# A state-space decoder layer on eight cores: du turned before it is split, the last product on VectorE, late mats on ScalarE, the gate by the silu table

### Which function is being tuned?

```python
# x (16, 64, 512); every layer ends with layernorm(x + layer(x))
proj = h @ W_in.T; x, gate = proj[..., :1024], proj[..., 1024:]
x = silu(causal_conv4(x) + conv_b)
ts, Bm, Cm = split(x @ W_x.T, [32, 16, 16]); each rms-normed
dt = softplus(ts @ W_dt.T + b_dt); A = -exp(A_log)
# scan over the 64 tokens, 16 states for each of 1024 channels
state = state * exp(dt[..., None] * A) + (dt * x)[..., None] * Bm[:, None, :]
y = einsum('bdn,bn->bd', state, Cm)
y = (y + x * D) * silu(gate)
out = y @ W_out.T
# linear cross attention: softmax(q) over channels, softmax(k) over tokens,
context = kh @ vh.T; out = context.T @ (qh * DH ** -0.5); out = out @ Wo + bo; normalised, * g * 8
# feed-forward 512 -> 1792 -> 512: silu(gate) * up, then down
```

### Which lines change?

`du` goes to TensorE unsplit: two matmuls against the identity, one for each half of the partitions, put the same turned `du` in both halves; ScalarE copies all of it rounded, and VectorE then overwrites the lower half with the rest (`du_low`). The gate is Silu straight from PSUM, between two table loads, at step 3. The last unit's product is made by VectorE in two halves, and the last three pairs of units, formerly two of them folded, are not folded. The factor `DH ** -0.5` of `mt` goes into the row of ones that gives its denominator; the second sequence's `mt` are written by ScalarE.

```diff
-HALVED = range(2, DUOS - 1)
-GATED = 4
+HALVED = range(2, DUOS - 3)
+GATED, GATES = 4, 3
-PREP = {"pe": {"dt": (-10, 0), "turn": (-5, 4)}, "act": {"soft": (-9, 1), "turn": (-5, 4)},
-        "dve": {"soft": (-9, 1), "du": (-7, 2)}}
+PREP = {"pe": {"dt": (-11, 0), "turn": (-6, 3)}, "act": {"soft": (-10, 1), "turn": (-6, 3)},
+        "dve": {"soft": (-10, 1), "du": (-8, 2), "low": (-5, 3)}}
-            pool.memset(ucat[64:65, :, P:P + 1], 1.0).then_inc(const_done, 1)
+            pool.memset(ucat[64:65, :, P:P + 1], DH ** 0.5).then_inc(const_done, 1)
-                if s >= 1:
+                if 1 <= s < UNITS:
                     products(s - 1)
 # ScalarE: gate_exps and gate_sigmoids go
+            def gates():
+                act.preload_act_table_set("silu_and_others")
+                for h in range(2):
+                    act.wait_ge(gate_full, h + 1)
+                    act.activation(sg[:, 4 * h:4 * h + 4, :], att_ps[h][:, :].rearrange("p (c t) -> p c t", c=4),
+                                   ACT.Silu).then_inc(gate_done, 1)
+                act.preload_act_table_set(LOG_EXP)
-                if s == 1:
-                    gate_sigmoids(0)
-                    gate_exps(1)
-                if s == 3:
-                    gate_sigmoids(1)
+                if s == GATES:
+                    gates()
+            def late_mat(c):
+                j = BC - 1
+                held, free = att_filled(act, f"mat{c}.{j}")
+                act.wait_ge(rz_done, 2 * j + c + 1)
+                for k in range(2):
+                    for r in (0, 64):
+                        ins = act.activation(mt[j][r:r + 64, 2 * c + k, 64 * j:64 * j + 64],
+                                             held[r:r + 64, k * (P + 1) + r:k * (P + 1) + r + 64], ACT.Copy,
+                                             scale=rz[r:r + 64, 2 * c + k:2 * c + k + 1])
+                ins.then_inc(free, 1)
             for t in range(TILES + 7):
...
                 if t < TILES:
                     exp_queries(t)
+                if 1 <= t <= 2:
+                    late_mat(t - 1)
 # VectorE: gate_bound and gate_silu go
+                if e > 0:
+                    dve.wait_ge(du_t_full, e)
                 dve.tensor_tensor(du[:, 0:n, :], dt[:, some, :], xs[:, some, :], ALU.mult).then_inc(du_done, 1)
-                dve.tensor_copy(du_hl[:, 0:n, :, 0, :].bitcast(F32R), by_row).then_inc(du_hi, 1)
-                dve.wait_ge(du_hi, e + 1)
-                dve.tensor_tensor(du_hl[:, 0:n, :, 1, :], by_row, du_hl[:, 0:n, :, 0, :],
-                                  ALU.subtract).then_inc(du_lo, 1)
+            def du_low(e):
+                first, n = DT_PARTS[e]
+                dve.wait_ge(du_t_hi, e + 1)
+                held = du_t[64:P, pair_slot(first // 2), first % 2:first % 2 + n, :, :]
+                dve.tensor_tensor(held, prep_ps[64:P, 0:n * BC * P].rearrange("p (c b d) -> p c b d", c=n, b=BC),
+                                  held.bitcast(F32), ALU.subtract).then_inc(du_t_done, 1)
+            def last_products():
+                u, b = UNITS - 1, BC - 1
+                dve.wait_ge(scan_done, UNITS)
+                dve.wait_ge(prod_used, DUOS - PRING)
+                for some in (slice(0, GN), slice(GN, GH)):
+                    dve.tensor_tensor(prod[:, (DUOS - 1) % PRING, some, b * L:(b + 1) * L], state[:, u % SRING, some, :],
+                                      c_all[:, (NH - 1) * GH + some.start:(NH - 1) * GH + some.stop, b * L:(b + 1) * L],
+                                      ALU.mult).then_inc(last_prod, 1)
             # keys "mat": the reciprocal stays for both sequences, mt for the first alone
-                    dve.wait_ge(rz_done, 2 * j + c + 1)
-                    for r in (0, 64):
-                        ins = dve.scalar_tensor_tensor(... scalar=DH ** -0.5 ...)
+                    if j == 0:
+                        dve.wait_ge(rz_done, c + 1)
+                        for r in (0, 64):
+                            ins = dve.tensor_tensor(...)
             # program order ahead of the loop
             copy_c(0)
+            du_low(0)
             copy_c(1)
...
-            gate_bound(0)
+            du_low(1)
+                if s == UNITS - 1:
+                    last_products()
+                    if name == "low":
+                        du_low(p)
 # TensorE: du_by_token
-                        mm = pe.transpose(prep_ps[:, (2 * c + b) * P:(2 * c + b + 1) * P],
-                                          du_hl[:, c, b, :, :].rearrange("p s l -> p (s l)"), ident[:, :])
+                        for r in (0, L):
+                            mm = pe.matmul(prep_ps[r:r + L, (2 * c + b) * P:(2 * c + b + 1) * P],
+                                           du[:, c, b * L:(b + 1) * L], ident[:, :], start=True, stop=True)
 # TensorE: sum_states
-                pe.wait_ge(prod_done, BC * (q + 1))
+                pe.wait_ge(prod_done, min(BC * (q + 1), UNITS - 1))
                 for n in range(left):
+                    if q == DUOS - 1 and n % GN == 0:
+                        pe.wait_ge(last_prod, n // GN + 1)
```

More of the change, by code:

```diff
@@ L42 @@
 NORM_SCALE = 2.0 ** 20
-EXP_MOST, EXP_TOP = 2.0 ** 120, 80.0
+EXP_TOP = 80.0
 LOG_EXP = "natural_log_exp_and_others"
@@ L147, in decoder @@
         log1 = lb("log1", [P, 2, 2, P])
-        du, du_hl = lb("du", [P, 2, P]), lb("du_hl", [P, 2, BC, 2, L])
+        du = lb("du", [P, 2, P])
         du_t = lb("du_t", [P, 2, 2, BC, P], F32R)
@@ L198, in decoder @@
             sem("b_hi_done"), sem("b_lo_done"), sem("diag_done"), sem("diag_d_done"))
-        gate_full, gate_exp, gate_step, gate_log, gate_sig, gate_done = (
-            sem("gate_full"), sem("gate_exp"), sem("gate_step"), sem("gate_log"), sem("gate_sig"), sem("gate_done"))
+        gate_full, gate_done = sem("gate_full"), sem("gate_done")
         cbc_full, cbc_done = sem("cbc_full"), sem("cbc_done")
[L202 to L206, removed]
+        dt_full, dt_min, dt_exp, dt_log, dt_done, du_done, du_t_full, du_t_hi, du_t_done = (
+            sem("dt_full"), sem("dt_min"), sem("dt_exp"), sem("dt_log"), sem("dt_done"), sem("du_done"),
+            sem("du_t_full"), sem("du_t_hi"), sem("du_t_done"))
+        decay_done, drive_full, scan_done, prod_done, half_done, last_prod, prod_used = (
+            sem("decay_done"), sem("drive_full"), sem("scan_done"), sem("prod_done"), sem("half_done"),
+            sem("last_prod"), sem("prod_used"))
         y_done, out_full = sem("y_done"), sem("out_full")
@@ L483, in du_by_token @@
                                prep_ps[:, 0:n * BC * P].rearrange("p (c b d) -> p c b d", c=n, b=BC),
-                               ACT.Copy).then_inc(du_t_done, 1)
+                               ACT.Copy).then_inc(du_t_hi, 1)
             def decays(s):
@@ L548, in _ @@
             du_by_token(1)
-            gate_exps(0)
             for s in range(UNITS):
@@ L695, in dt_times_x @@
                 dve.wait_ge(dt_done, e + 1)
-                dve.tensor_tensor(du[:, 0:n, :], dt[:, some, :], xs[:, some, :], ALU.mult).then_inc(du_done, 1)
-                dve.wait_ge(du_done, e + 1)
                 if e > 0:
                     dve.wait_ge(du_t_full, e)
-                by_row = du[:, 0:n, :].rearrange("p c (b l) -> p c b l", b=BC)
-                dve.tensor_copy(du_hl[:, 0:n, :, 0, :].bitcast(F32R), by_row).then_inc(du_hi, 1)
-                dve.wait_ge(du_hi, e + 1)
-                dve.tensor_tensor(du_hl[:, 0:n, :, 1, :], by_row, du_hl[:, 0:n, :, 0, :],
-                                  ALU.subtract).then_inc(du_lo, 1)
+                dve.tensor_tensor(du[:, 0:n, :], dt[:, some, :], xs[:, some, :], ALU.mult).then_inc(du_done, 1)
+            def du_low(e):
[4 more added lines that the diff above has]
+                                  held.bitcast(F32), ALU.subtract).then_inc(du_t_done, 1)
             def copy_c(g):
@@ L709, in copy_c @@
                                 c_ps[g % 2][:, :].rearrange("p (n t) -> p n t", n=GN)).then_inc(cbc_done, 1)
[L711 to L720, removed]
             def scan(u):
@@ L762, in keys @@
                     dve.reciprocal(rz[:, 2 * c:2 * c + 2], two[:, :, P:P + 1].squeeze(2)).then_inc(rz_done, 1)
-                    dve.wait_ge(rz_done, 2 * j + c + 1)
-                    for r in (0, 64):
[L765 to L769, removed]
+                    if j == 0:
+                        dve.wait_ge(rz_done, c + 1)
+                        for r in (0, 64):
+                            ins = dve.tensor_tensor(
+                                mt[j][r:r + 64, 2 * c:2 * c + 2, 64 * j:64 * j + 64], two[r:r + 64, :, r:r + 64],
+                                rz[r:r + 64, 2 * c:2 * c + 2].unsqueeze(2).to_broadcast([64, 2, 64]), ALU.mult)
+                        ins.then_inc(free, 1)
             dve.wait_ge(b_full, 1)
@@ L977, in du_by_token @@
                     pe.wait_ge(du_t_done, e)
-                pe.wait_ge(du_lo, e + 1)
```

(6 more changed lines are left out.)

### What does the profiler show before the change?

One profiled execution on the slowest core, in us unless ns is written; L12 is line 12 of the kernel. 1 busy time (PEld: TensorE's weight loads), 2 busy tenths in 40 slices (PEclk: granted clock), 3 DMA queues, 4 the chain that ended last, 5 costly groups with the idle time before them and its releaser, 6 DMA issues.

```text
span 180.9 us, 3015 instructions; the slowest of 8 cores (178.8 to 180.9 us)
## 1 busy us (share of the span) xinstructions
PE 141.6 (78%) x773; PEld 109.3 (60%) x773; DVE 116.1 (64%) x221; ACT 89.0 (49%) x243; POOL 90.8 (50%) x98
## 2 busy tenths in 40 slices
PE   0099875993699528999999967898498978999850
PEld 0099774991688316966766844532178934788740
DVE  0009648768999999589999940249998363355442
ACT  2016644749699717794774600022457735133701
POOL 7904059722379939999999997202447100000000
PEclk9999999699699985899999997899999999999998
DMA  4799999997100200000000000089999900000001
GB/s 111 216 311 355 270 308 321 303 326 166 44 0 0 58 2 4 2 0 0 4 0 0 2 0 0 0 281 257 308 309 362 369 11 0 0 0 4 0 0 58
DMA packets 6752, 21.53 MB, mean 119 GB/s; under 512 B 3248, under 2 KB 3504, under 8 KB 5840
## 3 DMA queue, kind: packets, MB, share of 16 engines
q1 hardware_dynamic: 5152, 10.23, 19.9%
q0 software_dynamic: 864, 11.01, 18.5%
q10 hardware_dynamic: 720, 0.09, 0.3%
HBM read 21.07 MB, written 0.26 MB: 118 GB/s over the span
## 4 chain that ended last, share of the span: by engine, by line
PE 56%; DVE 18%; issue 10%; ACT 6%; DMA 4%; POOL 3%; DVEq 1%; SPq 0%; ACTq 0%; POOLq 0%
PE bank L1241 7%; PE bank L1024 7%; PE bank L1001 6%; DMA win<-in_w_in 4%; PE bank L941 4%; PE bank L1033 4%; PE bank L1091 4%; PE bank L1195 4%; DVE state L728 3%; PE bank L1262 3%; PE bank L1223 2%; PE bank L1173 2%; PE bank L1181 2%; PE bank L961 2%; DVE xs L651 2%
## 5 line engine op out<-in xcount | busy, mean ns | idle before, releaser
L367 POOL TENSOR_TENSOR prod<-state,c_all 128x512 f32<-128x512 f32 x32 | 41.1, 1301 | 11.9 <-DVE state L728 11.9
L496 ACT ACTIVATE decay<-dt,neg_a 128x126 f32<-128x126 f32 x128 | 39.0, 389 | 5.2 <-DVE state L728 4.5
L728 DVE TENSOR_TENSOR_SCAN state<-decay,bank 128x512 f32<-128x512 f32 x32 | 37.9, 1207 | 4.3 <-PE bank L1001 3.0
L1001 PE MATMUL bank<-diag_hi,du_t 128*128 128x512 f32 x32 | 17.0, 530 | 11.2 <-DVE state L728 10.4
L1024 PEld LDWEIGHTS bank<-prod,ident 128*128 128x128 f32 x152 | 20.5, 209 | 5.1 <-issue 4.6
L1024 PE MATMUL bank<-prod,ident 128*128 128x128 f32 x152 | 21.5, 292 | 2.5 <-POOL prod L374 2.5
L374 POOL TENSOR_TENSOR prod<-prod 128x512 f32<-128x512 f32 x13 | 17.3, 1333 | 1.9
L941 PE MATMUL bank<-xt,win 128*128 128x128 f32 x64 | 9.3, 310 | 8.8 <-DMA win<-in_w_in 8.8
L651 DVE SCALAR_TENSOR_TENSOR xs<-bank,cw,xs 128x126 f32<-128x126 f32 (+2 forms) x24 | 6.8, 342 | 14.1 <-ACT xs L439 13.7
L1001 PEld LDWEIGHTS bank<-diag_hi,du_t 128*128 128x128 f32 x32 | 6.2, 195 | 15.8 <-issue 15.6
L941 PEld LDWEIGHTS bank<-xt,win 128*128 128x128 f32 x64 | 8.8, 223 | 8.8 <-issue 8.8
(11 more groups left out here) (166 smaller groups left out, 298.0 us busy)
## 6 DMA issues: line engine op xcount, KB each, us to landing
win<-in_w_in SPq DMA_DIRECT2D x8, 512.0 KB, 10.9
gw<-in_gate_w POOLq DMA_DIRECT2D x2, 1792.0 KB, 17.0
uw<-in_up_w POOLq DMA_DIRECT2D x2, 1792.0 KB, 14.7
dw<-in_down_w POOLq DMA_DIRECT2D x2, 1792.0 KB, 20.5
wout<-in_w_out SPq DMA_DIRECT2D x1, 2048.0 KB, 14.9
gs_bc<-in_gate_s SPq DMA_DIRECT2D x1, 896.0 KB, 15.1
c<-in_ctx SPq DMA_DIRECT2D x4, 128.0 KB, 2.8
xt<-in_x_t SPq DMA_DIRECT2D x1, 256.0 KB, 3.0
```

The source lines that it names most:

```text
L367: pool.tensor_tensor(prod[:, q % PRING, :, b * L:(b + 1) * L], state[:, u % SRING, :, :], c_all[:, h * GH:(h + 1) * GH, b * L:(b + 1) * L] ...
L496: ins = act.activation(decay[:, q % DRING, :, n, 1:L], dt[:, d, :].rearrange("p (b l) -> p b l", b=BC)[:, :, 1:L], ACT.Exp, scale=neg_a[:, ...
L728: dve.tensor_tensor_scan(state[:, u % SRING, :, :].rearrange("p n l -> p (n l)"), decay[:, q % DRING, b, :, :].rearrange("p n l -> p (n l) ...
L1001: mm = pe.matmul(to[:, :], du_t[:, pair_slot(p), d % 2, b, :], diag[:, b, h * GH:(h + 1) * GH, :].rearrange("p n l -> p (n l)"), start=(di ...
```

### How fast was the old version?

| | |
|---|---|
| time, median of 3 (lowest to highest) | 183.66 us (182.78 to 183.78) |
| the profiled execution's own time, and its span | 182.44 us, 180.9 us |
| busy: PE, DVE, ACT, POOL | 141.6, 116.1, 89.0, 90.8 us |
| chain that ended last, by engine | PE 56%, DVE 18%, issue 10%, ACT 6%, DMA 4%, POOL 3% |
| that chain by place | DVE from 54.9 to 68.3 us, PE from 68.5 to 104.6 us |
| DVE, the split of du for two chunks at once, means of its two instructions | 0.84 and 1.05 us, x3 |
| DVE, the gate's bound and its product | 0.85 and 0.68 us, x2 each |
| ACT, the gate's Exp, Ln, Exp | 0.59, 0.62, 0.63 us, x2 each |
| ACT, one table load | 1.28 us |
| first drive matmul, first scan | 31.32 us, 32.40 us |

### Did it help?

Change in run time: -3.5%.

| | before | after |
|---|---|---|
| time, median (lowest to highest) | 183.54 us (182.78 to 183.78) | 177.23 us (176.69 to 190.38) |
| ratio, 95% interval | | 0.9653 (0.9599 to 0.9707) |
| profiled execution, its span | 182.44 us, 180.9 us | 176.69 us, 175.1 us |
| granted clock, lowest and highest core | 0.931 to 0.948 | 0.965 to 0.977 |
| busy: PE, DVE, ACT, POOL | 141.6, 116.1, 89.0, 90.8 us | 143.8, 110.7, 91.5, 86.7 us |

What follows compares the result with a forecast made beforehand. Four stretches, each with another limit (VectorE, then TensorE in the scan; GpSimd behind it): gains of 1.2, 0.6, 2.8 and 1.1 us, together 5.7, take 183.66 to 178.0 us, between 175.0 and 181.2.

Steps and rivals of the forecast that it cites:

- the end of the scan: Behind the last scan: two folds and one product leave GpSimd, 3.8 us; TensorE then leads, last sum starts sooner, 2.8 us gained.
- The late mats: Among the first queries: VectorE is rid of two pairs of 0.59 us and their waits, reciprocals stay; 1.1 us gained.
- Ahead of the first scan: The split (1.9 us) leaves the chain, a longer turn and the subtraction come in; 0.6 us gained.
- In the middle of the scan: 2.5 us gained where VectorE leads and 1.3 lost where TensorE does; 1.2 us net gained.
- 2.5 us gained where VectorE leads: Mid-scan: gate's bound and product (3.1 us) leave VectorE; each chunk pair's split (1.9 us) becomes a subtraction of about 0.7.
- 3.8 us with two table loads, 3.7 before: nothing: The gate on ScalarE: takes 3.8 us with two table loads against 3.7 before, so no change in time.
- 1.3 us lost where TensorE does: Scan, 85 to 104 us, TensorE full: a pair's turn takes eight matmuls, 1.76 us, for four transposes, 0.44; 1.3 more.

### Why was the prediction right, and where its steps missed?

The forecast was 178.0 us, and the change brought 183.54 to 177.23 us, a ratio of 0.9653 (0.9599 to 0.9707).

**The main cause** is the end of the scan. Two folds, in which GpSimd adds eight products to four ahead of TensorE's sums, stood there and held up the last sums. With these folds and the last product put back on GpSimd, the stretch from the last scan to the last `y` takes 10.4 us instead of 7.3 on the median core; with the folds alone put back 8.6. The prediction gave 2.8 us to this stretch, and it measured 2.8. But its parts were weighed wrong. It took two folds and one product off GpSimd's queue, 3.8 us, and counted the product moved to VectorE as much as a fold, 1.25 us. With the product alone put back the last sum began 5.17 us behind the last scan's start, exactly as with the change; with the folds alone put back 6.47; with both, on a core at full clock, 6.88 (107.94 less 101.06). To the last `y`, at full clock, these are 7.65, 8.6 and 9.4 us beside 7.3. So the folds are worth 1.3 us, the product 0.35 us without them and 0.85 beside them, and the rest of the 3.1 us is the clock.

The prediction also had the last sum start 2.8 us sooner, with its length unchanged. It started 1.7 us sooner (6.89 to 5.17 us), and the other 1.1 us is the sum itself, 1.80 instead of 2.91 us: TensorE no longer idles 2.5 us for a fold, and its granted clock from 104 to 116 us is 1.00 on all cores instead of 0.86. That the two go together shows in the other kernels: the clock fell there on five of eight cores with folds and product put back and on two of eight with the folds alone, and on none of 40 cores in the changed kernel and the four that keep the late pairs unfolded. The amount was right by two errors that cancel: a start forecast too early, and a clock that wasn't counted.

**The late mats**, the second sequence's `mt`, were to give 1.1 us by leaving VectorE and gave 1.25. Put back on VectorE they cost 1.3 us in the same place, and ScalarE took them (two times 1.26 us) without holding up the rest of the query tiles.

**Ahead of the first scan** 0.6 us were forecast, the split gone from the chain and a longer turn and a subtraction in its place, and 0.95 measured: first `dt` to first drive 4.08 to 3.40 us, and the first scan after that another 0.3 sooner. The turn that takes the split's place was priced too high, as below: the first chunk's took 0.66 us, and half of the 1.76 us counted for a pair is 0.88. The first scan waited for a decay of ScalarE before and waits for the drive now; how the rest divides is not shown.

**In the middle of the scan** 1.2 us were forecast, 2.5 gained and 1.3 lost, and 1.0 measured (71.2 to 70.2 us on the median core; 1.3 by the mean), but the reasons given fail.

- "2.5 us gained where VectorE leads" counted the gate's bound and product. With the gate put back, Exp, Ln, Exp and two VectorE instructions for each half, the scan took 70.1 us and the kernel 176.80, 0.9682 (0.9659 to 0.9706) of the kernel before. The gate's part is nothing that can be measured. The step that failed is the one on ScalarE, "3.8 us with two table loads, 3.7 before: nothing". The block did last 3.7 us, but in one piece, and VectorE needs what ScalarE makes next. Counted from the first scan, the sixth unit's scan starts 1.5 us sooner than with the gate put back (14.9 us for 16.4); then VectorE waits 1.48 us for ScalarE on all eight cores, a wait that is not there with the gate put back, and the seventh scan starts no sooner (20.0 for 19.9). Whether the 1.5 us would reach the end with the block at another place was not tried. TensorE, full from 85 to 104 us (18.86 of 19 us before, 18.83 after), is not what swallowed them: with the turn put back the scan of the 21st unit and the last scan both start 2.2 us later behind the first `dt`, so what was gained ahead of that stretch came through it whole.
- "1.3 us lost where TensorE does" took the turn of `du`, which TensorE now makes by eight matmuls for a pair of chunks, as eight plain ones. At full clock they took 1.02 us for a pair and not 1.76, so the loss was 0.58 us (1.02 less 0.44); at half the clock one pair took 1.91. Their stationary operand has 64 columns and not 128: at full clock its records start 55 ns apart, and the last sum's, with 128 columns, 111.5. The Trainium skill says in "TensorE: Matmul & The Clock Gate", section "LDWEIGHTS (loading the stationary operand)", that the time of a weight load goes with its columns and not with its rows. By its formula 64 columns are an estimated 53 ns and 128 columns 107; the distances in the trace lie within 5 ns of both. The rows were 128 in both, so no run here shows that they do not matter.
- What did bring the time is the turn itself, over the clock as well as on VectorE. With the turn put back alone the scan took 71.4 us on the median core and 73.7 and 73.9 on two cores whose granted clock was 0.72 from 31 to 37 us. The kernel before had that dip on three of eight cores, whose scan took 72.8 us against 71.1 to 71.2 for the others. With the new turn none of 48 cores had it. Over the middle of the scan, 40 to 73 us, the granted clock was 0.79 to 0.85 before and 0.79 to 0.80 with the turn put back, and it is 0.84 to 0.95 with the change. How much of the gain is the clock and how much VectorE's relief was not separated, and what keeps the clock up stays open. TensorE is busy 1.66 us or more of the three before 31 us with the new turn; with the old one it was 0.79 to 1.53 us, but on cores with the dip (0.80 to 1.31) and without it (0.79 to 1.53) alike. Since the metric is the slowest core, a dip on a few cores counts only as far as those cores are the slowest: in the profile of the kernel before, the slowest core had it, with 180.9 us, and a core without it took 180.5; with the turn put back it was 178.6 and 176.8 us.

The two table loads that the gate now has were taken at 1.28 us each, with nothing beside them. In the trace the first load starts at 45.48 us, right behind the copy that ends at 45.46, and Silu at 46.77 right behind the load; the whole block lasts 3.7 us. Here the measurement and the Trainium skill differ: "ScalarE: Activation LUTs", section "What ACT_TABLE_LOAD costs", adds a drain of about 1.38 us to every switch to a different set. By that the block would be an estimated 2.8 us longer; the trace shows no such gap, and it decides.

**What wasn't foreseen** is a loss. From the first subtraction to the turned x2 the median core takes 29.0 us, 1.3 more than before (0.6 by the mean), since on six of eight cores the clock falls to 0.79 to 0.85 from 122 to 130 us; before it fell on three, to 0.81 to 0.91. The two cores that keep 1.00 take 27.9 us, and 27.7 before. The slowest cores of the two profiles both have it at 1.00 there, so it hardly shows in the time. It falls on one to seven cores in every kernel measured but the one with the folds alone put back, and what decides it stays open.

Open too: no run took the tail alone to the kernel before, so the parts are measured as what each takes away from the changed kernel, and not as what each adds to the old one. The median core's span, 174.4 us with the change, was 176.45 with the tail put back, 176.45 with the mats, 176.1 with the turn and 174.2 with the gate; these differences sum to 5.6 us, and the change gained 5.35.

### What carries over to other kernels?

Near the end of a pipeline, an instruction that spares a fast engine work can cost more on the slow engine that must run it: two folds of 1.26 us saved TensorE 1.8 us of matmuls and delayed its last sum by 1.3. Before you credit a relieved engine, look at what it will wait for next; 3.1 us taken from VectorE in the middle were worth nothing, since the same change gave ScalarE a block of 3.7 us in one piece, and VectorE waited 1.48 us behind it. And count a wait ahead of TensorE twice where the granted clock falls behind it: once for the wait, and once for the slower matmuls after it.

### What did the runs show of the hardware?

- The granted clock differs between cores that run the same program, and costs time where TensorE leads. With the folds and the product put back, the cores whose clock stayed at 1.00 took 9.4 us from the last scan to the last `y`, and the one whose clock was 0.74 and then 0.50 (its lower level, 1.2 of 2.4 GHz) took 11.7, with the same instructions in the same order.
- The last product, two pieces of 128x256 on VectorE while GpSimd was making its own, took 0.96 us on average for a piece, but on each core of the changed kernel one took 0.41 to 0.43 us and the other 1.49 to 1.58.
- VectorE's subtraction that reads PSUM and writes 64x512 took 0.69 us each time, and the old split, which reads SBUF alone, took, for 128x256, between 0.42 and 1.43 us for its subtraction and between 0.29 and 1.13 for its cast. The Trainium skill, "SBUF — State Buffer", section "SBUF: two separate sides", says that VectorE (in a two-port mode, or with two SBUF inputs against a GpSimd instruction that reads SBUF) and GpSimd hold their shared ports exclusively for a whole instruction; the spread agrees, though no run here took GpSimd away to show it.
